# One ring of 12 slots for dBx and h, a packed split of C, later sums, and u as GpSimd's last operation of a tile

## What was changed

One ring `hb` of 12 slots takes the place of `dBx` and `hst`: GpSimd writes dBx into a slot and the scan overwrites it with h. The credit of scans grows from 4 to 9. POOLED has six states in place of seven; their products and their sums on TensorE have fixed later places (POOL_AT, TOTAL_AT) and three slots. u of the next tile is GpSimd's last operation of a tile (i == 15, before i == 13). The split of C works on a packed [128, 196] layout that goes through DRAM, with its DMA issues on ScalarE's queue. `add_y` of a tile comes after the first scan of the next tile's loop, the projection of dt at state 0, softplus two states earlier, and softplus uses idle parts of `dt` and `u` for its own buffers.

```diff
-UB = 4
-NB = N // UB
 WP = W + 2
 PIECES = 1 + TILES
 REP = 3 * 2 * N
 LOW = 4 * N + 2 * R
 BSLOTS = 4
-POOLED = (1, 3, 4, 7, 9, 10, 12)
+HSLOTS = 12
+AHEAD = 9
+POOLED = (1, 2, 5, 9, 10, 12)
+POOL_AT = (6, 7, 9, 13, 14, 15)
+ROW_AT = (3, 4, 6, 10, 11, 13)
+TOTAL_AT = (6, 7, 11, 13, 14, 15)
+CSLOTS = 3
+PACK = 32 * T // 128
...
-        dBx, at = cut(0, 128, [UB, T])
-        hst, at = cut(at, 128, [UB, T])
+        hb, at = cut(0, 128, [HSLOTS, T])
         prod, at = cut(at, 128, [2, T])
-        pprod, at = cut(at, 128, [2, T])
+        pprod, at = cut(at, 128, [CSLOTS, T])
         b_sb, at = cut(at, 128, [BSLOTS, T])
-        c_sb, at = cut(at, 128, [2, T])
+        c_sb, at = cut(at, 128, [CSLOTS, T])
...
-        credits = [(h_ready, UB), (pprod_ready, NP), (dbx_ready, BSLOTS), (mean_mixed, 3)]
-        credits += [(s, 2) for s in (prod_used, pprod_used, ln1_turned, xn_ready, padded, silu_done, norm_scaled,
+        credits = [(h_ready, AHEAD), (pprod_ready, CSLOTS), (pprod_used, CSLOTS), (dbx_ready, BSLOTS), (mean_mixed, 3)]
...
-                        if i - 3 in POOLED:
-                            at = POOLED.index(i - 3)
-                            sp.wait_ge(pprod_ready, g * NP + (at + NP - 1 if at > 1 else (NP, NP - 1)[at]))
+                        if i in ROW_AT:
+                            at = ROW_AT.index(i)
+                            sp.wait_ge(pprod_ready, g * NP + (at + 1))
                             apart(sp)
-                            spread_row(c_sb[:, at % 2, :], bc_dram[par, 1], t, last, i - 3, c_spread[at % 2])
-                        if last and nxt and i == 4:
-                            store_rows(step + 1, other)
-                        if last and nxt and i == 6:
-                            load_c_rows(step + 1, other)
-                def step_body(k, c, nxt):
+                            spread_row(c_sb[:, at % CSLOTS, :], bc_dram[par, 1], t, last, POOLED[at],
+                                       c_spread[at % CSLOTS])
...
-                    pool.tensor_tensor(dBx[:, j, :], u[:, t, :], b_sb[:, j, :], ALU.mult).then_inc(dbx_ready, 1)
-                def times_c(g, i):
-                    at = POOLED.index(i)
-                    uses = (NP + 1 - at % 2) // 2
-                    pool.wait_ge(c_spread[at % 2], g * uses * 32 + (at // 2 + 1) * 32)
-                    pool.wait_ge(h_ready, g * N + (i + 1 + UB))
-                    pool.wait_ge(pprod_used, g * NP + (at + 1 if at > 1 else (2, 1)[at]))
-                    pool.tensor_tensor(pprod[:, at % 2, :], hst[:, i % UB, :], c_sb[:, at % 2, :],
+                    pool.tensor_tensor(hb[:, (t * N + i) % HSLOTS, :], u[:, t, :], b_sb[:, j, :],
+                                       ALU.mult).then_inc(dbx_ready, 1)
+                def times_c(g, t, at):
+                    i, j = POOLED[at], at % CSLOTS
+                    pool.wait_ge(c_spread[j], g * 64 + (at // CSLOTS + 1) * 32)
+                    pool.wait_ge(h_ready, g * N + (i + 1 + AHEAD))
+                    pool.wait_ge(pprod_used, g * NP + (at + 1))
+                    pool.tensor_tensor(pprod[:, j, :], hb[:, (t * N + i) % HSLOTS, :], c_sb[:, j, :],
                                        ALU.mult).then_inc(pprod_ready, 1)
                 def step_body(k, c, nxt):
                         apart(pool)
                         for i in range(N):
                             direct(g, t, i)
-                            if i - 3 in POOLED:
-                                times_c(g, i - 3)
-                            if i == 13:
+                            if i in POOL_AT:
+                                times_c(g, t, POOL_AT.index(i))
+                            if i == 15:
...
+                def store_rows(step, par):
+                    act.wait_ge(low_ready, step + 1)
+                    apart(act)
+                    act.dma_start(bc_dram[par].rearrange("w s n t -> (w s n) t"), lowrank[0:4 * N, :]).then_inc(b_stored, 16)
+                def load_packed(step, par):
+                    act.wait_ge(b_stored, step * 16 + 17)
+                    apart(act)
+                    act.dma_start(c_pk, bc_dram[par, 1].rearrange("s n (q x) -> (s n q) x", q=4)).then_inc(c_packed, 16)
                 def split_act_part(part, step):
                     if part == 0:
-                        act.wait_ge(c_loaded_rep, step * 48 + 48)
+                        act.wait_ge(c_packed, step * 16 + 16)
+                    else:
                         act.wait_ge(split_dve, step * 2 + 1)
-                        act.activation(sp_hi, c_rep, ACT.Copy).then_inc(split_act, 1)
-                    if part == 1:
-                        act.wait_ge(split_dve, step * 2 + 2)
-                        act.activation(sp_mid, c_rep, ACT.Copy).then_inc(split_act, 1)
+                    act.activation(split[:, part, :], c_pk, ACT.Copy).then_inc(split_act, 1)
+                def store_split(step):
+                    act.wait_ge(split_dve, step * 2 + 2)
+                    apart(act)
+                    act.dma_start(c3_dram.rearrange("r p x -> p r x"), split).then_inc(c3_stored, 16)
+                def load_split(step, par):
+                    act.wait_ge(c3_stored, step * 16 + 16)
+                    apart(act)
+                    act.dma_start(slot(bc, par), c3_dram.rearrange("r (m q) x -> (r m) (q x)", q=4)).then_inc(bc_loaded, 16)
                 def decay(g, k, t, i):
...
-                    act.wait_ge(h_ready, g * N + (i + UB - 1))
+                    act.wait_ge(h_ready, g * N + (i + AHEAD - 1))
...
-                            if following and i in (6, 7, 8):
-                                softplus_act(i - 6, *following)
+                            if following and i in (4, 5, 6):
+                                softplus_act(i - 4, *following)
                             if nxt and t == 1 and i == 12:
                                 low_act(step + 1)
-                            if nxt and t == 2 and i in (9, 12):
-                                split_act_part((9, 12).index(i), step + 1)
+                            if nxt and t == 1 and i == 14:
+                                store_rows(step + 1, (c + 1) % 2)
+                            if nxt and t == 2 and i == 2:
+                                load_packed(step + 1, (c + 1) % 2)
+                            if nxt and t == 2 and i == 3:
+                                split_act_part(0, step + 1)
+                            if nxt and t == 2 and i == 7:
+                                split_act_part(1, step + 1)
+                            if nxt and t == 2 and i == 11:
+                                store_split(step + 1)
+                            if nxt and t == 2 and i == 14:
+                                load_split(step + 1, (c + 1) % 2)
...
-                def split_dve_part(part, par, step):
+                        dve.tensor_tensor(total, total, mag, ALU.subtract).then_inc(dt_ready, 1)
+                def split_dve_part(part, step):
                     dve.wait_ge(split_act, step * 2 + (part + 1))
-                    if part == 0:
-                        dve.scalar_tensor_tensor(c_rep, sp_hi, split_mask[:, 0:1], c_rep,
-                                                 ALU.mult, ALU.add).then_inc(split_dve, 1)
-                    if part == 1:
-                        dve.scalar_tensor_tensor(slot(bc, par), sp_mid, split_mask[:, 1:2], c_rep,
-                                                 ALU.mult, ALU.add).then_inc(split_dve, 1)
+                    dve.tensor_tensor(split[:, 2, :] if part else c_pk, c_pk, split[:, part, :],
+                                      ALU.subtract).then_inc(split_dve, 1)
...
-                    n = g * N + i
-                    before = (i - UB) % N
+                    n, here = g * N + i, hb[:, (t * N + i) % HSLOTS, :]
                     dve.wait_ge(dA_ready, n + 1)
                     dve.wait_ge(dbx_ready, n + 1 + BSLOTS)
-                    if before in POOLED:
-                        dve.wait_ge(pprod_ready, g * NP + POOLED.index(before) + 1 + (NP if i >= UB else 0))
-                    dve.tensor_tensor_scan(hst[:, i % UB, :], dA[i % 2], dBx[:, i % BSLOTS, :],
-                                           carry[:, t * N + i:t * N + i + 1], ALU.mult, ALU.add).then_inc(h_ready, 1)
-                def times_c(g, i):
+                    dve.tensor_tensor_scan(here, dA[i % 2], here, carry[:, t * N + i:t * N + i + 1],
+                                           ALU.mult, ALU.add).then_inc(h_ready, 1)
...
+                                times_c(g + 1, after, 0)
+                            if i == 1 and t > 0:
+                                add_y(k, c, t - 1, g - 1)
+                            if i in (6, 7, 8):
                                 if t < TILES - 1:
-                                    softplus_dve(i - 8, t + 1, step)
+                                    softplus_dve(i - 6, t + 1, step)
```

(159 more changed lines are left out.)

22 lines of the change are left out of this document (10 added, 12 removed).

## The program it belongs to

```python
xs = jnp.stack([x0, x1, x0[..., ::-1], x1[..., ::-1]], axis=1)
xdbl = jnp.einsum('bkdl,kcd->bkcl', xs, x_proj_w)
dts, Bs, Cs = jnp.split(xdbl, [R_, R_ + N_], axis=2)
dts = jnp.einsum('bkrl,kdr->bkdl', dts, dt_proj_w)
dts = jax.nn.softplus(dts + dt_proj_b[None, :, :, None])
A = -jnp.exp(A_logs).reshape(K_, D_, N_)

def step(h, inp):
    xt, dtt, Bt, Ct = inp
    h = h * jnp.exp(dtt[..., None] * A) + (dtt * xt)[..., None] * Bt[:, :, None, :]
    return (h, jnp.einsum('bkdn,bkn->bkd', h, Ct))
...
_, ys = jax.lax.scan(step, h0, inps)
```

## The kernel as it stood

| what | value |
|---|---|
| time, median of 3 runs | 12,391.49 us |
| the profiled execution's own time | 12,299.27 us |
| its span in the profile | 12,297.5 us |
| TensorE (PE) busy | 8,248.0 us, 67% |
| VectorE (DVE) busy | 9,660.2 us, 79% |
| ScalarE (ACT) busy | 4,799.4 us, 39% |
| GpSimd (POOL) busy | 9,048.2 us, 74% |
| mean granted TensorE clock | 0.831 |
| DMA queue of the row spreads, share of 16 engines | 51.1% |

### Its profile

One profiled execution on the slowest core, in us unless ns is written; L12 is line 12 of the kernel. 1 busy time (PEld: TensorE's weight loads), 2 busy tenths in 40 slices (PEclk: granted clock), 3 DMA queues, 4 the chain that ended last, 5 costly groups with the idle time before them and its releaser, 6 DMA issues.

```text
span 12297.5 us, 131506 instructions
## 1 busy us (share of the span) xinstructions
PE 8248.0 (67%) x24508; PEld 4346.1 (35%) x24508; DVE 9660.2 (79%) x7926; ACT 4799.4 (39%) x8142; POOL 9048.2 (74%) x4788
## 2 busy tenths in 40 slices
PE   5677667766667666666666666677666667666666
PEld 2333333334333333333433333333343333333334
DVE  6888888855788888886478888888647888888854
ACT  2444444442344444444234444444423444444442
POOL 3999899941489899984139989998414998999941
PEclk9888888886788888888678888888867888888876
DMA  3666666640366666654036666666403666666630
GB/s 98 193 192 184 182 195 188 184 108 6 97 184 188 180 189 190 185 181 111 5 94 190 188 181 188 185 185 184 111 5 94 189 187 181 188 190 192 185 92 8
DMA packets 754965, 1861.74 MB, mean 151 GB/s; under 512 B 176631, under 2 KB 177976, under 8 KB 753668
## 3 DMA queue, kind: packets, MB, share of 16 engines
q1 hardware_dynamic: 754532, 1857.39, 51.1%
HBM read 1824.88 MB, written 32.11 MB: 151 GB/s over the span
## 4 chain that ended last, share of the span: by engine, by line
issue 30%; POOL 22%; DVE 17%; PE 13%; DMA 9%; SPq 4%; ACT 2%; POOLq 1%; DVEq 1%; ACTq 0%
POOL arena L496 15%; DMA arena<-bc_scratch 9%; DVE arena L872 9%; POOL arena L505 6%; PE ps L1278 3%; PE ps L1185 3%; SPq L403 3%; DVE arena L883 2%; PE ps L1307 2%; DVE xconv L837 2%; PE ps L1270 1%; POOL arena L488 1%; ACT ps L616 1%; POOL arena L474 1%; PE ps L1128 1%
## 5 line engine op out<-in xcount | busy, mean ns | idle before, releaser
L872 DVE TENSOR_TENSOR_SCAN arena<-ps,carry,arena 128x784 f32<-128x784 f32 x3072 | 5579.3, 1837 | 759.5 <-POOL arena L496 635.2
L496 POOL TENSOR_TENSOR arena<-arena 128x784 f32<-128x784 f32 x3072 | 5893.7, 1944 | 209.1 <-DVE arena L872 156.6
L1185 PE MATMUL ps<-arena,ident 128*128 128x392 f32 x12288 | 5150.6, 567 | 0.0
L616 ACT ACTIVATE ps<-arena,negA 128x784 f32<-128x784 f32 x3072 | 2814.5, 916 | 5127.1 <-DVE arena L872 5127.1
L1185 PEld LDWEIGHTS ps<-arena,ident 128*128 128x128 f32 x12288 | 2706.2, 223 | 1874.9 <-issue 835.6
L505 POOL TENSOR_TENSOR arena<-arena 128x784 f32<-128x784 f32 x1344 | 2669.7, 1986 | 582.6 <-PE ps L1185 519.9
L1177 PE MATMUL ps<-arena,sel 96*128 (+1 forms) x3456 | 949.5, 359 | 2500.6 <-DVE arena L883 2405.3
L883 DVE TENSOR_TENSOR arena<-arena,ps 128x784 f32<-128x784 f32 x1728 | 1640.6, 949 | 530.6 <-PE ps L1177 419.8
L474 POOL TENSOR_TENSOR arena<-arena,neg_half 112x4 f32<-112x4 f32 (+1 forms) x176 | 204.8, 1180 | 1879.5 <-DVE arena L991 1693.0
L1177 PEld LDWEIGHTS ps<-arena,sel 96*128 96x128 bf16 x3456 | 265.9, 100 | 3412.7 <-DVE arena L883 2619.3
L488 POOL TENSOR_TENSOR arena<-arena,xconv 128x784 f32<-128x784 f32 x192 | 394.0, 2052 | 557.4 <-DVE arena L852 557.4
(11 more groups left out here) (142 smaller groups left out, 6325.1 us busy)
## 6 DMA issues: line engine op xcount, KB each, us to landing
arena<-bc_scratch SPq DMA_DIRECT2D x2944, 392.0 KB
arena<-bc_scratch SPq DMA_DIRECT2D x2944, 196.0 KB
arena<-bc_scratch SPq DMA_DIRECT2D x192, 98.0 KB, 3.8
bc_scratch<-arena SPq DMA_DIRECT2D x64, 196.0 KB, 3.4
xconv<-in_x SPq DMA_DIRECT2D x8, 1176.0 KB, 14.8
xn_scratch<-arena SPq DMA_DIRECT2D x4, 2352.0 KB, 10.6
arena<-xn_scratch SPq DMA_DIRECT2D x4, 2352.0 KB, 13.7
arena<-in_x SPq DMA_DIRECT2D x4, 2352.0 KB, 24.9
```

Of the source, the lines that this page charges most:

```text
L496: pool.tensor_tensor(dBx[:, j, :], u[:, t, :], b_sb[:, j, :], ALU.mult).then_inc(dbx_ready, 1)
L616: act.activation(dA[i % 2], dt[:, t, :], ACT.Exp, scale=negA[:, k * UPS + t * N + i:k * UPS + t * N + i + 1]).then_inc(dA_ready, 1)
L872: dve.tensor_tensor_scan(hst[:, i % UB, :], dA[i % 2], dBx[:, i % BSLOTS, :], carry[:, t * N + i:t * N + i + 1], ALU.mult, ALU.add).then_i ...
L1185: mm = pe.matmul(ps[:, y_bank + h, 0:RCH], ident[:], buf[:, h * RCH:(h + 1) * RCH], start=False, stop=False, skip_group_check=True)
```

## Timing with the edit

The kernel now needs 4.2% more time.

The changed kernel took 12,907.75 us (median of 4 runs, 12,877.24 to 12,935.25) against 12,390.47 us before: a ratio of 1.042 (95% interval 1.039 to 1.044), so 4.2% slower. The profiled execution took 12,898.36 us, its span 12,895.6 us.

The account below looks back on a forecast made before the run. It took GpSimd as the bound of the scan stage: 44.0 us of work plus about 2.1 us of waits make 46.1 us a tile, 3.9 us less in 192 tiles, or 750 us, so 11,640 us, range 11,400 to 12,030.

Parts of the forecast that it names:

- GpSimd's work falls by 2.0 us a tile to 44.0 us: Scan stage: one of seven h*C products a tile, 1.99 us, leaves GpSimd, so 46.0 us of work becomes 44.0.
- VectorE stays near 43 us a tile: Scan stage: VectorE gains a 0.95 us product but loses the full-row split, 1.4 us a tile for its second part.
- The split on packed rows costs about a quarter: VectorE's split of C: rows a quarter as long cost a quarter of 4.18 us a step for the second part.
- The ring and the later sums shrink GpSimd's waits to 2.1 us a tile: Scan stage: running nine ahead and later sums cut GpSimd's idle 4.0 us a tile to about 2.1.
- the 750 us that were forecast: Scan stage: total gain claimed, 3.9 us less a tile in 192 tiles.
- The strongest way to be slower: TensorE's C-row bank: VectorE's waits, up to 4.0 us, twice a tile reach GpSimd; 52 us a tile; slower: chance 0.06.

## Afterwards

### Why the prediction was wrong

It said 11,640 us, faster; the kernel took 12,907.75 us.

The main cause: VectorE's three softplus operations a tile read both inputs from SBUF, and such an operation is held up while GpSimd works. The change let GpSimd run nine operations ahead of the scan in place of four, and put softplus two states earlier, where GpSimd has four dBx operations in a row to do; the three operations went from 870 to 1,737 us in all (the first from 2.62 to 5.82 us on average, its median from 1.76 to 7.23 us), and each hold-up stops the scans for which GpSimd then waits. With one input of the three moved to PSUM they took 0.96 us each, VectorE's work a tile fell from 47.0 to 41.5 us, and the changed kernel took 0.967 of the kernel before, not 1.042; the kernel before with the same input took 0.974, so with the hold-up out of softplus in both the change no longer costs. With the lead alone put back to four it took 1.006, with VectorE's softplus alone put back to its states 1.013.

The Trainium skill says in "SBUF — State Buffer", section "Who interferes with whom", that a VectorE instruction with two SBUF inputs contends with a GpSimd instruction that reads SBUF, and that one with at most one SBUF input, outside the modes that use two ports, doesn't. The trace agrees on which operations suffer: 5.82 us on average with two SBUF inputs, 0.96 us with one. In the section "SBUF: two separate sides" of that page the Trainium skill says that whichever of the two starts first has the ports that they share for its whole instruction, and the other waits. The trace goes further: in the case shown VectorE waited not for one GpSimd instruction of 1.83 us, but for a run of four, 7.3 us.

Point by point:

- *GpSimd's work falls by 2.0 us a tile to 44.0 us.* Right, and a little more: 46.2 became 43.4 us.
- *VectorE stays near 43 us a tile.* This step failed. It counted operations by their means in the old profile, as if a mean were the operation's own cost. The mean of 2.62 us for an operation that takes 0.97 us alone already had the hold-up in it, and the 4.18 us mean of the split's second part too (single ones took from 1.63 to 6.30 us). VectorE's 43.4 us of work a tile became 47.0 us, and GpSimd waited for it.
- *The split on packed rows costs about a quarter.* Near in total, 98.6 against 378.1 us for both parts; but 0.77 us on average for 196 columns has hold-up in it, as the median is 0.36 us.
- *The ring and the later sums shrink GpSimd's waits to 2.1 us a tile.* This failed too: GpSimd idled 9.5 us a tile, and 5.5 us even with the hold-up taken out of softplus. The wait of dBx for the scan did go away, but the products' wait for TensorE grew from 520 to 883 us, and was still 816 us with the PSUM input. With that input in both kernels and the lead put back to four, the change gains 139 us (11,766.75 against 11,906.0 on the same chip), under a fifth of the 750 us that were forecast; a lead of nine showed no gain on top.
- *The strongest way to be slower: VectorE waits for C rows in TensorE's crowded bank, 12,780 us.* The time came close, at 12,907.75 us, by luck: that wait fell from 420 to 197 us, and with `add_y`, whose wait for the late sums rose from 8 to 231 us, VectorE's waits for TensorE in the scan still fell from 538 to 428 us. What held VectorE was its own softplus.

What stays open: at some boundaries between two GpSimd operations VectorE got in and at others it did not (the third softplus operation had a median of 2.05 us, the first of 7.23 us), and no run isolated what decides it. In the changed kernel the last product of a tile waits for TensorE, u stands behind it, and VectorE's scans wait 710 us for the dBx that follow (635 us before; with the PSUM input 695 and 438 us); that putting u last costs this was read from the trace and not run by itself.

### What to carry to other kernels

Where VectorE and GpSimd share a stage, don't carry the mean of a VectorE operation with two SBUF inputs into a sum: look at its minimum and maximum first, and take a wide spread as time in which it was held up by GpSimd, which will grow when GpSimd is given more to run without a gap. A deeper buffer that lets the neighbour run ahead is no gain by itself where the neighbour can shut the engine out; reading one input of such operations from PSUM gave 2.6% even in the kernel without the change (in a run with other values of dt). Before putting an operation at another place, ask also whose bank it frees: with ScalarE's part late, TensorE stood still for 957 us.

### What the runs showed of the hardware

A VectorE operation held up by GpSimd counts as busy in the profile, so VectorE's busy share of 80% hid some 1,180 us of standing still (1,737 us for three operations that took 555 us with a PSUM input in all but 12 of the 576). A small operation can be held up as long as a large one: a subtraction of 196 columns took from 0.33 to 2.07 us in the changed kernel, and from 0.36 to 7.87 us once softplus read from PSUM. So the hold-up also moves: with softplus out of the way in the old kernel, the first subtraction of its split went from 1.73 to 7.48 us on average. And it works the other way round: GpSimd's products took 1.82 us at the least, 1.99 us on average and 2.67 us at the most in the old kernel, and 1.85 us on average and 1.97 us at the most with the PSUM input.
